# First attention layer: softmax division moved behind the output projection, denominators per query row, raw attended values copied by ScalarE, 22 value places

**Profile.** The page is one execution under the profiler, slowest core; times in us unless marked ns, Lnnn a source line. Parts: engine busy times, 40 slices in busy tenths (PEclk is TensorE's granted clock), DMA queues, the critical chain, the costliest instruction groups (busy, mean ns, idle before and its releaser), DMA issues. The chain is left out here.

```text
span 2428.1 us, 42038 instructions
## 1 busy us (share of the span) xinstructions
PE 2321.3 (96%) x15776; PEld 1441.9 (59%) x15776; DVE 1947.7 (80%) x3225; ACT 1742.3 (72%) x2681; POOL 1222.4 (50%) x631
## 2 busy tenths in 40 slices
PE   7999999999999999999999968999999999999997
PEld 5766766767766766667667644544444444444444
DVE  6888888898889888888898885666778877887862
ACT  6777777777777777777777744656777777777774
POOL 2687597696696696696786773321211012011000
PEclk9999999999999999999999987999999999999999
DMA  3000000000000000000000001001000000000001
GB/s 90 14 1 29 14 1 29 15 29 1 15 29 1 15 29 1 15 29 1 1 29 1 1 33 47 1 1 34 25 30 29 1 29 29 1 29 1 1 1 28
DMA packets 26918, 43.24 MB, mean 18 GB/s; under 512 B 3032, under 2 KB 24032, under 8 KB 24672
## 3 DMA queue, kind: packets, MB, share of 16 engines
q1 hardware_dynamic: 26720, 40.56, 4.9%
HBM read 25.87 MB, written 14.68 MB: 17 GB/s over the span
## 5 line engine op out<-in xcount | busy, mean ns | idle before, releaser
L1787 DVE TENSOR_REDUCE la_mxc<-la_ring 128x1 f32<-128x402 f32 x1024 | 536.1, 570 | 139.4 <-PE la_ring L1421 127.2
L725 ACT ACTIVATE SP<-SP 128x1024 f32<-128x1024 f32 (+1 forms) x448 | 441.9, 1010 | 228.4 <-DVE SP L848 228.1
L1617 ACT ACTIVATE la_pT<-la_st 128x1024 f32<-128x1024 f32 (+1 forms) x448 | 454.1, 1025 | 144.1 <-PE la_st L1451 110.7
L718 ACT COPY SP<-S 128x512 f32<-128x512 f32 (+1 forms) x832 | 469.3, 592 | 81.6 <-PE S L498 49.2
L836 DVE TENSOR_TENSOR mxk<-S,mxk 128x512 f32<-128x512 f32 (+1 forms) x704 | 484.3, 688 | 53.8 <-ACT SP L718 6.7
L848 DVE TENSOR_TENSOR SP<-SP,pM 128x1024 f32<-128x1024 f32 (+1 forms) x448 | 499.3, 1134 | 0.7 <-PE pM L560 0.7
L543 PE MATMUL pO<-SP,V 128*64 128x256 f32 x3276 | 397.0, 386 | 15.4 <-DVE OA L856 15.4
L414 POOL TENSOR_TENSOR acc<-SP 128x2048 f32<-128x2048 f32 x63 | 290.0, 4604 | 233.1 <-ACT SP L725 231.9
L496 PE MATMUL S<-qh,cTh 128*128 128x512 f32 (+1 forms) x832 | 344.8, 414 | 1.3 <-DVE mxk L836 1.3
L418 POOL TENSOR_TENSOR acc<-SP,acc 128x2048 f32<-128x2048 f32 x63 | 288.2, 4574 | 107.7 <-ACT SP L725 106.4
L498 PE MATMUL S<-qh,cTl 128*128 128x512 f32 (+1 forms) x832 | 327.8, 394 | 0.0
(11 more groups left out here) (236 smaller groups left out, 3187.5 us busy)
## 6 DMA issues: line engine op xcount, KB each, us to landing
kv_scratch<-kv SPq DMA_DIRECT2D x8, 1664.0 KB, 5.4
la_kvb<-kv_scratch SPq DMA_DIRECT2D x8, 1664.0 KB, 7.0
ctx_tok<-in_ctx SPq DMA_DIRECT2D x8, 768.0 KB
out<-xs SPq DMA_DIRECT2D x4, 256.0 KB, 2.3
xs<-in_x SPq DMA_DIRECT2D x1, 896.0 KB, 9.1
SP<-in_L_xattn_wq SPq DMA_DIRECT2D x1, 512.0 KB, 3.8
SP<-in_L_xattn_wk SPq DMA_DIRECT2D x1, 512.0 KB, 4.6
V<-in_L_xattn_wv SPq DMA_DIRECT2D x1, 512.0 KB, 6.4
```

What stands on the lines that cost most here:

```text
L718: nc.scalar.copy(SP[0:w, n % NB, tile_slot(t), :], ring[(KT * n + t) % RING][0:w, :]).then_inc(s_ev, 1)
L725: nc.scalar.activation(tiles, tiles, ACT.Exp).then_inc(ex, 1)
L1617: nc.scalar.activation(pT[0:w, i % 3, :], st[i % 2][0:w, :], ACT.Exp).then_inc(ex, 1)
L1787: nc.vector.reduce_max(mxc[:, c % 2, qt, j, k:k + 1], bank(("M", c, m))[:, 0:CH], AX.X).then_inc(r_dve, 1)
```

**Timings so far.**

| what | value |
|---|---|
| time, median of 3 runs | 2431.34 us (2430.55 to 2438.07) |
| the profiled execution | 2429.99 us, span 2428.1 us |
| busy share of the span | TensorE (PE) 96%, VectorE (DVE) 80%, ScalarE (ACT) 72%, GpSimd (POOL) 50% |
| busy from 100 to 1400 us (inside the first layer) | PE 1263.05, DVE 1131.07, ACT 965.97, POOL 976.92 of 1300 us |
| granted TensorE clock, 100 to 1400 us | 1.00 |

**Computes.**

```python
normed = hidden_states * rsqrt(mean(hidden_states ** 2) + EPS) * norm_w
q = split_heads(normed @ wq)             # 8 x 16 heads x 256 x 64
k = split_heads(key_value_states @ wk)   # 8 x 16 heads x 1601 x 64
v = split_heads(key_value_states @ wv)
scores = einsum('bhqd,bhkd->bhqk', q, k)
attn = softmax(scores, axis=-1)
ctx = einsum('bhqk,bhkd->bhqd', attn, v)
return hidden_states + ctx.reshape(b, 256, 1024) @ wo
```

**Modification.** The denominators become four matmuls with the sums `dsum` as the stationary operand and one column of ones moving, so that `pX` holds one denominator for each query row, head and query tile (four columns), and the reciprocal is 128x4. ScalarE copies the undivided attended values to `OA`. Each head is projected by itself with 64 contraction rows, into `pT` and `pX`, and four `scalar_tensor_tensor` on 128x128 multiply each by its reciprocal and add it to `xs`. In TensorE's order the projection comes ahead of the denominators, both stand behind `scores(n, 12)`, and `make_v(n, 3)` moves behind `values(n-1, 1)`, and waits for `y_add`. In VectorE's order the reciprocal and the additions come between the maxima of tile 11 and those of tile 12. The value buffer has 22 places, 20 before.

```diff
@@ -272,7 +272,7 @@
     VP = 4
     VW = VP * P
     NV = NP // VP
-    VR = 20
+    VR = 22
 
     with ExitStack() as ctx:
         def sb(name, shape, dt=F32):
@@ -298,7 +298,7 @@
         acc = sb("acc", [P, TG * 2 * LQ])
         dsum = sb("dsum", [P, 2, 2 * LQ])
         ones = sb("ones", [P, HD0])
-        rden = sb("rden", [P, LQ])
+        rden = sb("rden", [P, 2 * QT])
         wkvh = sb("wkvh", [P, 2 * D], F32R)
         wkvl = sb("wkvl", [P, 2 * D], F32R)
         bkv = sb("bkv", [P, 2 * D])
@@ -335,7 +335,7 @@
         v_mm, v_ev = sem("v_mm"), sem("v_ev")
         pv, o_ev = sem("pv0"), sem("o_ev")
         d_mm, den_r = sem("d_mm"), sem("den_r")
-        y_mm, y_add = sem("y_mm"), sem("y_add")
+        y_mm, y_half, y_add = sem("y_mm"), sem("y_half"), sem("y_add")
         kv_mm, kv_ev, kv_bias, kv_rot, kv_cos, kv_done, kv_out = (
             sem("kv_mm"), sem("kv_ev"), sem("kv_bias"), sem("kv_rot"), sem("kv_cos"), sem("kv_done"), sem("kv_out"))
         padded, ones_set = sem("padded"), sem("ones_set")
@@ -522,6 +522,8 @@
                     else:
                         after(pe, v_ev, i)
                     pe.wait_ge(q_lo, min(n + (2 if beat >= 2 else 1), NP))
+                    if beat == 3:
+                        after(pe, y_add, n - 1)
                     if kt == 0:
                         pe.wait_ge(ct_lo, (m * VP // NP0 + 1) * NG)
                     b, w = m * VP // NP0 % 2, width(kt)
@@ -566,8 +568,8 @@
                     pe.wait_ge(psum_done, 5 * (n + 1))
                 else:
                     pe.wait_ge(fold_done, 5)
-                for h in range(2):
-                    last = nc.tensor.matmul(value_bank(n)[h * HD0:(h + 1) * HD0, LQ:2 * LQ], ones[:], dsum[:, n % 2, h * LQ:(h + 1) * LQ],
+                for i in range(2 * QT):
+                    last = nc.tensor.matmul(pX[:, LQ + i:LQ + i + 1], dsum[:, n % 2, i * P:(i + 1) * P], ones[:, 0:1],
                                             start=True, stop=True)
                 last.then_inc(d_mm, 1)
 
@@ -588,12 +590,14 @@
                 p = n % NP0
                 pe.wait_ge(o_ev, n + 1)
                 after(pe, ct_lo, turned_by(n + 2))
-                after(pe, v_ev, made(n + 2, 1))
+                after(pe, v_ev, made(n + 2, 2))
                 after(pe, kv_ev, kv_done_by(n + 2, (KV_SECOND, KV_THIRD)))
                 after(pe, y_add, n)
                 for qt in range(QT):
-                    last = nc.tensor.matmul(pT[:, qt * D:(qt + 1) * D], OA[:, qt * P:(qt + 1) * P],
-                                            wo_sb[:, p, :], start=True, stop=True)
+                    for h, y in enumerate((pT, pX)):
+                        rows = slice(h * HD0, (h + 1) * HD0)
+                        last = nc.tensor.matmul(y[:, qt * D:(qt + 1) * D], OA[rows, qt * P:(qt + 1) * P], wo_sb[rows, p, :],
+                                                start=True, stop=True)
                 last.then_inc(y_mm, 1)
 
             def context_turn(b, g, bank):
@@ -661,10 +665,6 @@
                 if old and n <= NP:
                     values(n - 2, 2)
                     values(n - 2, 3)
-                    if n < NP:
-                        denominators(n - 2)
-                if n == NP + 1:
-                    denominators(n - 2)
                 if now and p in KV_SECOND:
                     layer1_kv(n, KV_SECOND[p])
 
@@ -679,20 +679,21 @@
                 if n == NP:
                     values(n - 1, 1)
                     values(n - 1, 2)
-                    denominators(n - 2)
                     values(n - 1, 3)
                 if now and p in KV_THIRD:
                     layer1_kv(n, KV_THIRD[p])
 
                 if now:
                     scores(n, KT - 1)
-                    make_v(n, 3)
                 if n == 0:
                     tensor_round(pe, 1)
                 if old:
                     project(n - 2)
+                    denominators(n - 2)
                 if prev and n < NP:
                     values(n - 1, 1)
+                if now:
+                    make_v(n, 3)
                 if now:
                     if n == 0:
                         pe.wait_ge(ct_lo, turned_by(n))
@@ -733,6 +734,11 @@
                         act.wait_ge(pv, 4 * (VP * before + VP - 1) + kb // TG + 1)
                     w = width(kt)
                     nc.scalar.copy(V[0:w, i % VR, :], (pT if beat == 1 else pX)[0:w, :]).then_inc(v_ev, 1)
+
+            def attended_copy(n):
+                act.wait_ge(pv, 4 * n + 4)
+                after(act, y_mm, n)
+                nc.scalar.copy(OA[:], value_bank(n)[:, 0:LQ]).then_inc(o_ev, 1)
 
             def context_copy(b, g, bank):
                 act.wait_ge(ct_mm, b * NG + g + 1)
@@ -791,6 +797,8 @@
                 if prev:
                     exps(n - 1, 2)
                     exps(n - 1, 3)
+                if old:
+                    attended_copy(n - 2)
                 if now and p in KV_SECOND:
                     kv_copy(b, KV_SECOND[p])
                 if now:
@@ -850,10 +858,8 @@
             def weigh(n):
 
                 dve.wait_ge(d_mm, n + 1)
-                nc.vector.reciprocal(rden[:], value_bank(n)[:, LQ:2 * LQ]).then_inc(den_r, 1)
-                dve.wait_ge(den_r, n + 1)
-                after(dve, y_mm, n)
-                nc.vector.tensor_tensor(OA[:], value_bank(n)[:, 0:LQ], rden[:], ALU.mult).then_inc(o_ev, 1)
+                after(dve, y_add, n)
+                nc.vector.reciprocal(rden[:], pX[:, LQ:LQ + 2 * QT]).then_inc(den_r, 1)
 
             def other_half(n, step):
 
@@ -881,8 +887,15 @@
             def add(n):
 
                 dve.wait_ge(y_mm, n + 1)
-                x = xs[:, n // NP0 * QT * D:(n // NP0 + 1) * QT * D]
-                nc.vector.tensor_tensor(x, pT[:, 0:QT * D], x, ALU.add).then_inc(y_add, 1)
+                dve.wait_ge(den_r, n + 1)
+                for h, y in enumerate((pT, pX)):
+                    if h:
+                        dve.wait_ge(y_half, n + 1)
+                    for qt in range(QT):
+                        x = xs[:, (n // NP0 * QT + qt) * D:(n // NP0 * QT + qt + 1) * D]
+                        last = nc.vector.scalar_tensor_tensor(x, y[:, qt * D:(qt + 1) * D], rden[:, h * QT + qt:h * QT + qt + 1], x,
+                                                              ALU.mult, ALU.add)
+                    last.then_inc(y_add if h else y_half, 1)
 
             def context_low(b, g, bank):
                 dve.wait_ge(ct_hi, b * NG + g + 1)
@@ -931,8 +944,6 @@
                     vector_inverse_rms(dve)
                 if n + 1 < NP:
                     q_low(n + 1)
-                if old and n < NP:
-                    weigh(n - 2)
                 if prev:
                     subtract(n - 1, 4)
                 if now:
@@ -943,17 +954,19 @@
                     maxima(n, [9, 10, 11])
                     if n == 0:
                         vector_turned(dve, 0)
+                if old and n < NP:
+                    weigh(n - 2)
+                    add(n - 2)
+                if now:
                     maxima(n, [12])
                 if n == 0:
                     vector_turned(dve, 1)
-                if old and n < NP:
-                    add(n - 2)
                 if prev:
                     subtract(n - 1, 6)
                 if n == NP:
                     other_half(n - 1, 0)
+                    other_half(n - 1, 1)
                     weigh(n - 2)
-                    other_half(n - 1, 1)
                     add(n - 2)
                 if n == NP + 1:
                     weigh(n - 2)
```

**Forecast.** TensorE was taken to bound the first layer, plus waits on VectorE and ScalarE. Most of 1.1 us won back less 0.8 us of added TensorE work gave 0.3 us in 62 rounds, 19 us: 2412 us, range 2383 to 2448.

**After the run.** About level: a run takes 0.27% more time than it did.

The changed kernel takes 2439.14 us, median of 20 runs (2436.39 to 2444.24); the kernel before took 2432.14 us in as many runs on the same chips. The ratio is 1.0027, with a 95% interval of 1.0019 to 1.0034: 7 us slower. 2412 us was forecast. The profiled execution of the changed kernel has a span of 2435.9 us, against 2428.1 us.

The account below looks back on a forecast made before the run.

Parts of the forecast that it names:

- about 1.1 us of a round: TensorE's waits on VectorE and ScalarE (0.53, 0.38, 0.52 us), with what modelled matmul ends hide: about 1.1 us lost per round.
- the net: Waits won back less TensorE's added work: 0.3 us less in each of 62 rounds, 19 us.
- Most of the 1.1 us: Share of TensorE's waits expected back, with VectorE's chain shorter and ScalarE's second-layer copy expected earlier.
- The price on TensorE: Denominators and projection, eight instructions each, loads estimated at 120 ns: 1.9 us against 1.1, 0.8 us more per round.
- the way to the other side: Sixteen loads at 190 ns unhidden: 3.0 us, 1.9 more; kernel near 2480 us. Slower by over 0.3%: chance 0.23.
- VectorE's side: VectorE's chain without large reciprocal and multiplication, four additions at 280 ns (1.1 us for 0.41): about 1.3 us shorter.
- which I count as nothing: Two extra value places free ScalarE from a wait every fourth round; counted as no gain.

**Why the prediction was wrong.**

The kernel became 0.27% slower (2439.14 against 2432.14 us), where 2412 us, 20 us faster, was forecast. The main cause is that on TensorE, the engine that bounds the layer, the new form and order cost 0.89 us in a mean round, while the waits that the change takes away were worth 0.78 us. Both numbers are bracketed by one kernel: the old one without the division (ScalarE copies the undivided values) and with 22 places in the value buffer, whose TensorE does the old work and waits for nothing. Its mean round takes 21.29 us, the old kernel's 22.07 and the changed kernel's 22.18 us; its time was 51 us below the old one's (2383.3 us). The difference of 0.11 us, in 62 rounds, is 7 us. The largest part of the cost is the one-column form of the denominators: with their four old instructions put back, and nothing else, a round of the changed kernel got 0.50 us shorter and the kernel took 2409.4 us, 1.05% less than the old one.

- **What bounds the layer.** The forecast said TensorE, with what VectorE and ScalarE impose on it. Right: with only the denominators put back to four instructions, the 0.50 us saved in a round came off the time whole (2409.4 us).
- **What the waits are worth: the step that failed.** The forecast read waits of 0.53 and 0.38 us in one plain round and of 0.52 us in one with key and value work, called it "about 1.1 us of a round" with what the modelled ends hide, and multiplied by 62. The second round had lost only 0.65 us. The rounds differ by their place in a batch, which has pairs 0 to 7. Pairs 6 and 7 lost 1.05 and 1.11 us (21.33 and 21.42 against 20.28 and 20.31 without the waits), pair 0 1.17 and pair 4 1.26, but pair 1 only 0.07, pairs 2 and 3 about 0.5 and pair 5 0.65 us; the mean of the eight is 0.78. And only 0.57 us of that is the division: with the division alone left out the old kernel took 2398.2 us, and the 22 value places made the rest. The worth of the waits alone, 0.78 us for 1.1, is 0.32 us of the 0.41 us by which the net missed (0.30 gained was forecast, 0.11 was lost).
- **What was got back of it.** "Most of the 1.1 us" was forecast. The waits of the attended values and the turned maxima went whole (the idle times of matmuls that the profile shows were 28.7 us in 1000 and are 3.9). The copy of keys and values didn't come early enough: the projection stands 0.7 us earlier in the new order and waits for it again, about 0.25 us in four pairs of eight, an estimate of 0.12 us in a mean round. It is counted in the 0.89 us.
- **The price on TensorE.** Forecast 0.8 us from the two operations alone, measured 0.89, but made up otherwise; that the two lie close is luck. Denominators and projection together take 1.63 us where they took 1.11 (1.07 with nothing waited for), not 1.9: eight loads of 128 columns follow one another every 0.12 us in the denominators, as estimated, but the two heads' loads of the projection start within 0.01 us of each other and share the time. The rest, which the forecast hadn't, is 0.21 us between tile 12's scores and the projection (the wait of 0.12 us and about 0.09 for the change to 64 rows), and two times 0.10 us where attended values now run straight into scores or a value tile; 0.06 us came back at the turned maxima. With the denominators ahead of the projection, 0.32 us of it went and the kernel took 2421.4 us, 0.6% faster than before: the order of two blocks is enough to turn the sign.
- **Small matmuls that don't hide their loads, the way to the other side.** At 0.19 us for each of sixteen loads it would have led to 2480 us. It didn't happen: denominators' loads start 0.12 us apart though each record lasts 191 ns. The Trainium skill, in "TensorE: Matmul & The Clock Gate", section "LDWEIGHTS (loading the stationary operand)", gives the ns of a load as its columns divided by 1.2, whatever the rows; for 128 columns that makes an estimate of 107 ns. The traces agree: 0.11 us apart with 128 rows when the denominators stand first (0.88 us for eight), and 0.10 to 0.11 us from one pair to the next with 64 rows.
- **VectorE's side.** The forecast had VectorE 1.3 us shorter in a round, with four additions of 280 ns each in place of one of 410. An addition took 346 ns, and VectorE was busy for 69 us less over the span, 1.1 us in a round. It had the slack; the size was off without effect.
- **The two extra value places, "which I count as nothing".** Wrong. With one more place alone the old kernel took 2427.5 us, 7 us less, and with 20 places the changed kernel took 2463.9 us, 22 us or more above its 2439.1. ScalarE, blocked by a place for 1.7 us in a round with keys and values, delays their copy, and the projection waits for that copy. The new order puts the projection 0.7 us earlier, with denominators, additions and maxima behind it; that is the likely reason why the places are worth more there, and no run tries it apart.

What wasn't tried apart is small: the start and the end of the layer and the second layer together lengthened the span by 3.5 us, and its last two rounds shortened it by 2.7 us.

**What to carry to other kernels.**

Taking waits away by giving the bounding engine another form of the same work pays only if the form costs less than the waits, so measure both in every kind of round: here one round in eight lost 0.07 us to waits and another 1.26. A matmul of one moving column costs its weight load; four such matmuls in fp32 (eight instructions, each with a load of 128 columns) took 0.98 us for the 512 sums of a pair, where four instructions with 64 stationary and 256 moving columns took 0.5. On an engine whose array changes shape between blocks, order the blocks so that few changes fall behind long matmuls. And don't let an engine wait for a free buffer ahead of a copy that the critical engine needs.

**What the runs showed of the hardware.**

- A weight load didn't go ahead of the running matmul where the used shape of the array changed (128x128 to 64x128, 128x64 to 128x128, and back); each such change behind a matmul of 256 or 512 columns cost TensorE about 0.1 us (0.33 us from the start of a 512-column matmul to the next start, against 0.23). Where the shape stayed, the load started a whole matmul, 0.23 us, earlier.
- 64-row matmuls of two heads, into two PSUM banks, ran side by side: starts 0.01 us apart, and 0.65 us for both heads' projection, against 0.54 us for the one with 128 rows where nothing was waited for. "TensorEngine Tiling (Array Packing)" of the Trainium skill, section "Key Properties", says that different tiles can load weights and multiply in parallel; the starts at 901.09 and 901.10 us agree.
- A reciprocal on 128x256 took 1748 ns and one on 128x4 182 ns; a `scalar_tensor_tensor` from PSUM on 128x128 took 346 ns, against 410 ns for a plain addition on twice the elements.
